# A branch hint at the top of every engine loop, in a fused tokenizer, attention and expert kernel

**Profile.** The page is one execution under the profiler, slowest core; times in us unless marked ns, Lnnn a source line. Parts: engine busy times, 40 slices in busy tenths (PEclk is TensorE's granted clock), DMA queues, the critical chain, the costliest instruction groups (busy, mean ns, idle before and its releaser), DMA issues.

```text
span 3805.8 us, 70861 instructions
## 1 busy us (share of the span) xinstructions
PE 3539.8 (93%) x24532; PEld 2949.4 (77%) x24532; DVE 2879.6 (76%) x6401; ACT 973.9 (26%) x1442; POOL 731.4 (19%) x908
## 2 busy tenths in 40 slices
PE   6888849999999999689999999999999999999997
PEld 6888824555555555489999989999999999999995
DVE  7677568888888888367787777778777777877776
ACT  2444405555555556311101100100110010011001
POOL 2434433333333333220000000000000000000000
PEclk9999959999999999789999999999999999999999
DMA  5555443434444442120000000000000000000000
GB/s 187 198 195 186 157 135 82 105 96 99 95 98 95 99 93 62 45 87 1 22 13 17 15 22 8 15 22 8 22 15 22 8 15 22 8 22 15 15 1 21
DMA packets 99495, 232.56 MB, mean 61 GB/s; under 512 B 13329, under 2 KB 53905, under 8 KB 99153
## 3 DMA queue, kind: packets, MB, share of 16 engines
q1 hardware_dynamic: 99152, 228.00, 20.6%
HBM read 153.59 MB, written 74.38 MB: 60 GB/s over the span
## 4 chain that ended last, share of the span: by engine, by line
PE 52%; DVE 4%; issue 2%; DMA 1%; DVEq 0%; ACT 0%; POOL 0%; POOLq 0%; SPq 0%
PE c_q_ps L1456 11%; PE c_q_ps L1458 11%; PE c_q_ps L1457 11%; PE c_y_ps L1507 4%; PE c_y_ps L1508 3%; PE c_y_ps L1509 3%; PE c_y_ps L1491 2%; PE c_y_ps L1486 1%; DVE c_h_res L1430 1%; PE c_x_ps L1476 1%; PE c_x_ps L1477 1%; PE c_x_ps L1478 1%; PE c_x_ps L1529 1%; PE c_x_ps L1528 1%; PE c_x_ps L1518 1%
## 5 line engine op out<-in xcount | busy, mean ns | idle before, releaser
L1456 PE MATMUL c_q_ps<-c_p_hi,c_xt_hi 128*128 128x384 f32 x2560 | 896.3, 350 | 33.1 <-issue 14.6
L1458 PE MATMUL c_q_ps<-c_p_hi,c_xt_lo 128*128 128x384 f32 x2560 | 875.9, 342 | 0.0
L1457 PE MATMUL c_q_ps<-c_p_lo,c_xt_hi 128*128 128x384 f32 x2560 | 873.0, 341 | 0.0
L713 DVE TENSOR_REDUCE b_neg_max<-b_mx_ps 128x1 f32<-128x512 f32 (+3 forms) x1536 | 685.3, 484 | 117.2 <-PE b_mx_ps L814 79.7
L680 ACT ACTIVATE b_ex<-b_st_ps 128x1024 f32<-128x1024 f32 (+1 forms) x512 | 496.6, 971 | 458.7 <-PE b_st_ps L834 448.0
L1456 PEld LDWEIGHTS c_q_ps<-c_p_hi,c_xt_hi 128*128 128x128 f32 x2560 | 490.4, 192 | 72.3 <-issue 20.1
L811 PE MATMUL b_mx_ps<-b_ks,b_qs 96*128 96x512 bf16 (+3 forms) x1536 | 428.6, 317 | 90.1 <-DVE b_consts_bf L706 29.7
L1457 PEld LDWEIGHTS c_q_ps<-c_p_lo,c_xt_hi 128*128 128x128 f32 x2560 | 490.6, 192 | 25.5
L1458 PEld LDWEIGHTS c_q_ps<-c_p_hi,c_xt_lo 128*128 128x128 f32 x2560 | 490.0, 191 | 0.0
L1280 DVE SCALAR_TENSOR_TENSOR c_qkv<-c_q_ps,c_w,c_qkv 128x384 f32<-128x384 f32 x560 | 345.4, 617 | 117.6 <-PE c_q_ps L1458 103.7
L1280 DVE SCALAR_TENSOR_TENSOR c_qkv_odd<-c_q_ps,c_w,c_qkv_odd 128x384 f32<-128x384 f32 x560 | 345.1, 616 | 109.9 <-PE c_q_ps L1458 101.4
(11 more groups left out here) (181 smaller groups left out, 5565.3 us busy)
## 6 DMA issues: line engine op xcount, KB each, us to landing
a_x_in<-x_t SPq DMA_DIRECT2D x16, 2048.0 KB, 9.5
s_pieces<-a_pieces SPq DMA_DIRECT2D x16, 1920.0 KB, 7.5
b_qs<-s_pieces SPq DMA_DIRECT2D x64, 240.0 KB
b_ks<-s_pieces SPq DMA_DIRECT2D x64, 240.0 KB
s_h<-a_h SPq DMA_DIRECT2D x16, 640.0 KB, 10.3
s_v<-a_v_out SPq DMA_DIRECT2D x16, 640.0 KB, 3.4
b_qs<-s_pieces SPq DMA_DIRECT2D x64, 160.0 KB
b_ks<-s_pieces SPq DMA_DIRECT2D x64, 160.0 KB
```

The costliest lines, as they stand in the source:

```text
L713: last = nc.vector.tensor_reduce(neg_max[:, g % 2, j, to:to + 1], mx_bank[:, unit % 2, col:col + k1 - k0], AX.X, ALU.max, negate=True)
L1456: nc.tensor.matmul(dst, xt_hi[:, s, c, rows], p_hi[:, c, e], start=(c == 0), stop=False)
L1457: nc.tensor.matmul(dst, xt_hi[:, s, c, rows], p_lo[:, c, e], start=False, stop=False)
L1458: last = nc.tensor.matmul(dst, xt_lo[:, s, c, rows], p_hi[:, c, e], start=False, stop=(c == NC - 1))
```

**Timings so far.**

| quantity | value |
|---|---|
| time, median of 3 runs | 3808.94 us (3796.15 to 3812.09) |
| profiled execution, span from first to last instruction | 3805.8 us (its own time is recorded only as this span) |
| TensorE (PE): busy, share | 3539.8 us, 93% |
| TensorE weight loads (PEld): busy, share | 2949.4 us, 77% |
| VectorE (DVE): busy, share | 2879.6 us, 76% |
| ScalarE (ACT): busy, share | 973.9 us, 26% |
| GpSimd (POOL): busy, share | 731.4 us, 19% |
| mean granted clock of TensorE | 0.953 |
| chain that ended last | PE 52%, DVE 4%, issue 2% |

**Task.**

```python
def _L0_tok_ref(x, weight, weighted_sum):                 # x: 16 x 512 x 256 x 4
    return jnp.einsum('bhid,oi,od->bho', x, weighted_sum, weight)

def _L0_attn_ref(x, Wq, bq, Wk, bk, Wv, bv, Wo, bo):
...
    scores = jnp.einsum('bhqd,bhkd->bhqk', Q, K) / math.sqrt(D_K)
    scores = jnp.where(causal, scores, -jnp.inf)
    weights = jax.nn.softmax(scores, axis=-1)
    attn = jnp.einsum('bhqk,bhkd->bhqd', weights, V)
...
    return attn @ Wo.T + bo

def _forward(hidden_states, sim_matrix, gates, q_proj, k_proj, v_proj, o_proj):
...
    logits = xn @ sn - jax.nn.sigmoid(gates)
    gated = jax.nn.relu(logits)
...
    w = jax.nn.softmax(masked, axis=-1)
    def moe_proj(p):
        y = jnp.einsum('nc,ech->neh', x, p)
        return jnp.einsum('ne,neh->nh', w, y)
    q = moe_proj(q_proj).reshape(b, t, -1)
    k = moe_proj(k_proj).reshape(b, t, -1)
    v = moe_proj(v_proj).reshape(b, t, -1)
    h = q.shape[-1]
    scores = jnp.einsum('bth,bsh->bts', q, k) / jnp.sqrt(jnp.asarray(h, q.dtype))
...
    o = jnp.einsum('bts,bsh->bth', attn, v).reshape(n, h)
    z = jnp.einsum('ne,nh->enh', w, o)
    out = jnp.einsum('enh,ehc->nc', z, o_proj)

h = _L0_tok_ref(x, L0_tok_weight, L0_tok_weighted_sum)
h = jnp.concatenate([h, txt], axis=1)                      # 512 + 128 tokens
h = h + _L0_attn_ref(_layernorm(h, axis=-1), ...)
h = h + _L0_ffn_ref(_layernorm(h, axis=-1), ...)
return h
```

**Modification.** Each engine loop is opened with an option that puts one hint instruction at the top of the loop's body. The hint names the branch that closes that same loop and the place it goes to. Nothing else in the program changes. The diff has the eight loop statements; two of them, `iterate` in the attention and in the expert stage, stand for all engines that run the stage through it. `nc.Fori` with one engine is what `sp.Fori` and the like call, and `hint_back_edge` is off there.

```diff
@@ tokenizer stage: SyncE, ScalarE, VectorE, GpSimd, TensorE
-            with sp.Fori(1, B // 2 - 2) as i:
+            with nc.Fori(1, B // 2 - 2, engines=[sp.engine], hint_back_edge=True) as i:
...
-            with act.Fori(1, B // 2 - 1) as i:
+            with nc.Fori(1, B // 2 - 1, engines=[act.engine], hint_back_edge=True) as i:
...
-            with dve.Fori(1, B // 2 - 1) as i:
+            with nc.Fori(1, B // 2 - 1, engines=[dve.engine], hint_back_edge=True) as i:
...
-            with pool.Fori(1, B // 2 - 1) as i:
+            with nc.Fori(1, B // 2 - 1, engines=[pool.engine], hint_back_edge=True) as i:
...
-            with pe.Fori(1, B // 2 - 1) as i:
+            with nc.Fori(1, B // 2 - 1, engines=[pe.engine], hint_back_edge=True) as i:
                 for s in range(2):
                     step(2 * i + s, s, True)
@@ attention stage, iterate(eng, step)
-            with eng.Fori(1, B // 2 - 1) as i:
+            with nc.Fori(1, B // 2 - 1, engines=[eng.engine], hint_back_edge=True) as i:
                 step(2 * i, 0, True, True, True)
                 step(2 * i + 1, 1, True, True, True)
@@ expert stage, SyncE
-            with sp.Fori(0, B - 3) as b:
+            with nc.Fori(0, B - 3, engines=[sp.engine], hint_back_edge=True) as b:
                 step(b, True, True)
```

**After the run.** The kernel now needs 0.83% less time.

| quantity | before | with the hints |
|---|---|---|
| time, median of 4 runs | 3805.45 us (3796.15 to 3812.09) | 3773.34 us (3764.62 to 3779.58) |
| ratio | 1 | 0.9917, 95% interval 0.9896 to 0.9938 |
| profiled execution, span | 3805.8 us | 3762.9 us (its own time 3764.62 us) |
| mean granted clock of TensorE | 0.953 | 0.959 |

The kernel is faster by 0.8%, 32 us. The profiled execution with the hints is the fastest of its four, and that of before is above its median, so the two spans lie 43 us apart, 11 us more than the medians. Most of that difference lies in two stretches: from the first L811 to the first L1440, the attention stage, 10.9 us less (1084.2 to 1073.4), and from there to the end, the expert stage, 30.9 us less (2211.1 to 2180.2).

The account below looks back on a forecast made before the run. TensorE, 93% busy and carrying 52% of the chain that ended last, was taken as the bound; 23 us (expert) plus 15 to 22 us (attention) made 38 to 45 us off, forecast 3768 us, 8 times in 10 between 3745 and 3810.

Parts of the forecast that it names:

- 38 to 45 us: Attention and expert loops: the total time that goes if the instructions at the loop heads are fetched in time.
- The pauses of "issue" are the engine waiting for the loop's head: TensorE, five pauses per loop: 22.1 us ahead of L811 (attention), 14.6 us ahead of L1456 (expert), read as waiting for instructions.
- the tokenizer stage, where the prediction counted nothing: Tokenizer loop: TensorE shows no such pause there, so no gain was counted.
- Expert stage, 23 us: Expert loop, bound by TensorE: 14.6 us of pauses plus 8.6 us of lost clock lie on the path.
- The clock term: Expert loop: lower granted clock after each pause costs TensorE about 1.7 us more per branch, 8.6 us for five.
- Attention stage, 15 to 22 us: Attention loop: gain credited from TensorE's five pauses (22.1 us) and VectorE's five (15.4 us), which overlap.
- if the instructions at the head are fetched in time: Attention and expert loops: the condition under which 38 to 45 us go.
- Crediting both engines' pauses once: Attention loop: VectorE's 15.4 us of pauses overlap TensorE's 22.1 us, so 15 to 22 us were credited for both.
- The way to the other side: Head fetch lost or displacing next instructions: pauses stay, as many again on TensorE, 37 us more, about 3845 us; slower: 0.06.

**Why the prediction was right, and where a size was off.**

The forecast was 3768 us, from 3745 to 3810; measured were 3773.34 us, from 3805.45 us before. The gain was sized too high all the same: 38 to 45 us were added up, from the 3808.94 us known then, and 32 us came. The expert stage was sized right. In the attention stage the prediction took the fetch to be in time, which it was not, and left out the clock that the pauses cost there too: errors of opposite sign, and that they partly cancel is luck.

**The main cause.** TensorE, the busiest engine of both loops (607 of the 638 us of the attention loop's five rounds, 1,325 of 1,345 us of the expert loop's), stood at each taken closing branch of the attention and the expert loop until the instructions of the loop's head had been fetched: 3.4 to 5.7 us a branch by the trace's records. With the hint the fetch comes ahead of the branch in the expert loop, where the branch takes 0.45 us. Hints on TensorE alone made the kernel 26 us faster (3778.66 us), hints on all other engines alone changed nothing (ratio 0.9997, 0.9986 to 1.0007), and TensorE's attention loop moved without a hint kept all ten pauses (3796.79 us, ratio 0.9985). So it is TensorE's hints that carry the gain, not the shift of the code. What the other engines' hints add beside TensorE's, 5 us by the medians, lies within the noise (0.9896 to 0.9938 with all hints, 0.9920 to 0.9953 with TensorE's alone).

**The pauses of "issue" are the engine waiting for the loop's head: right.** The prediction read them so because there were as many as taken branches and nothing else released them. The trace bears it out: before the change, every one of the ten pauses lies at a branch of 3.4 us or more, and TensorE goes on 2.3 to 3.3 us after the last instruction packet around the branch has started. In the expert stage the chain of work that ended last ran through five of these waits, 12.7 us, before the change; after it none at these branches is longer than 0.33 us. In the tokenizer stage, where the prediction counted nothing, TensorE's branches took 0.2 us, and no packet came through TensorE's instruction queue between 134 and 440 us, from the first round to the loop's end; that loop has some 780 instructions a round by the trace's records, the attention loop 2,753 and the expert loop 3,205. The Trainium skill, "Runtime: NRT & Kernel Launch", section "Instruction fetch mechanics", says that a taken branch whose target lies outside the current "2-page window" forces a fetch of the target page before execution can go on. On the wait the trace agrees, with those 3.4 to 5.7 us; two pages are too few for TensorE here, since the tokenizer's loop of 780 instructions, some three packets' worth (an estimate from 3,205 instructions in 13 packets a round of the expert loop), fetched nothing.

**Expert stage, 23 us (14.6 us of pauses and 8.6 us of clock): right.** The five rounds of the loop took 25.0 us less: TensorE's idle time fell by 13.4 us, and its busy time by 11.6 us with practically the same matmuls. By the trace's clock records 8.5 us of that lie right behind the five branches, where the clock no longer fell to half; the rest lies elsewhere in the rounds and may be no more than the difference between executions. The clock term was nearly half. The whole stage was 30.9 us shorter in the two profiled executions, but that of the kernel with hints was its fastest of four (3764.62 of 3764.62 to 3779.58 us), so what goes beyond the loop's 25 us can't be put down to the hints; with TensorE's hints alone the rounds took 20.3 us less.

**Attention stage, 15 to 22 us: too much.** The stage gained 10.9 us, the loop's five rounds 13.7. The step that failed is the condition "if the instructions at the head are fetched in time": TensorE's five pauses went only from 22.1 to 14.2 us, because its fetch still started 0.1 to 2.8 us after the branch. Loaded so that the branch stands at place 200 of a block of 256 instructions (the unit that loops are placed by; a packet of the queue holds about as many, an estimate from 2,753 instructions in 11 packets a round), the same hinted loop had none of these pauses, its branches took 0.34 to 0.39 us, its five rounds 609.3 us in place of 624.1, and the kernel took 3755.61 us. The other way round, the expert branch at place 4 of its block brought its pauses back (2.15 to 3.92 us a branch) and cost 0.6% of the time (ratio 0.9930 in place of 0.9872). So a hint here is worth its full price only where the branch stands well behind the start of its block. It takes both: without a hint the attention loop so placed took 629.3 us, against 637.8 before.

**The clock in the attention stage: left out.** The prediction counted the clock in the expert stage alone. Before the change the granted clock also fell to 0.50 behind each of the five attention branches (0.50 from 814 to 820 us, behind the branch at 810.8 us); with the hints it still did so behind three, and with the branch at place 200 behind none. TensorE's busy time in the five rounds, over the same 6,242 matmuls, was 606.7, 601.5 and 595.6 us. So of the 28.5 us that those rounds gave once the fetch came in time, 11.1 us are clock and 17.4 us idle time, by single profiles. With the fetches of both loops in time the kernel gained 49 us (3755.61 us, against 3804.48 us beside it), more than the 38 to 45 us that the prediction gave for that case.

**Crediting both engines' pauses once: right.** TensorE's and VectorE's pauses in the attention stage overlap: with all hints but TensorE's, VectorE's five pauses of 15.4 us were gone and the kernel's time stayed (ratio 0.9997). What each engine's hints give to the attention loop by itself is not settled. Its five rounds took 3.2 us less with TensorE's hints alone and 5.3 us less with those of the others alone, but in the latter profile the expert rounds were 3.8 us shorter too, where TensorE's pauses had stayed: differences of this size are within what profiles scatter.

**The way to the other side, a fetch that is lost or displaces others: it did not happen.** TensorE's instruction queue carried 206 packets in place of 214, not more, and the hint itself took TensorE 0.03 to 0.05 us.

Open: when exactly the hinted fetch goes out. With the attention branch at place 200 the packet started 4.1 to 4.8 us ahead of it, though TensorE had entered that block some 9 us ahead (200 instructions at 2,753 in 122 us, an estimate). The expectation that it goes out as soon as the block is reached is too simple; that the distance counts is shown, by two places, 200 and 4. Where in their blocks the two branches stood in the kernel with plain hints is not known, nor how far behind the start of its block a branch has to stand.

**What to carry to other kernels.**

A long engine loop can pay at each taken branch: on TensorE here the loops of 2,753 and 3,205 instructions did (3.4 to 5.7 us a branch), one of 780 did not. A profile shows it as "issue" on the engine at the loop's first instruction, once per taken branch, with a lower clock behind it on TensorE. A hint removes it if the closing branch stands far enough into its block, so look at the pauses again after the hint and move the loop if some are left. Count the clock that a pause costs, in every loop that has such pauses: here it was nearly as much as the pause in the expert loop, and 11 of 28.5 us in the attention loop, where the prediction left it out.

**What the runs showed of the hardware that was not expected.**

- Without a hint TensorE's instruction queue had two packets around nine of the ten taken branches, and TensorE went on 2.3 to 3.3 us after the second had started. With the hint one of the two was gone, and the branch was shorter even where the other came too late (2.5 to 5.1 us in place of 4.2 to 5.7 in the attention loop). That the packet that went is the next block of the straight line of code is not shown, but it fits the run with the loop moved and no hint: there one packet came 4.7 to 4.8 us ahead of the attention branch, and the branch stood 3.3 to 4.3 us, over the other alone.
- The place of a loop in its blocks changed the kernel's time without any hint, by 0.15% (ratio 0.9985, 0.9975 to 0.9994).
- Runs of one and the same kernel differ in how much of the time TensorE's clock is granted: with the hints, spans of 3762.9, 3770.6 and 3777.8 us came with a mean clock of 0.959, 0.957 and 0.955.
